# A gated graph network on one core: preparation of coming graphs spread over other turns, first sum on GpSimd, four result buffers, loops written out

## The edit

The preparation of a pair is spread over six turns. In turns counted from the pair's first: statistics 0; moments 1 (was 0, later in the turn); rstd and shift 1 (was 0); first half of the first state 1, second half 2 (was 0 and 1); adjacency tile 2 (as before); high part, low part and transpose 3 (was 2); first sum 5 on GpSimd (was 3, on VectorE). The product of a result with the mask stands at the end of VectorE's turn, behind the low part of the aggregate; it stood between L700 and L708. Results go round four buffers, two of them the freed `n` tiles, where two were used. The loops are written out, so every turn has its own instructions.

```diff
-        y = [adj_in[1][:, 2 * i:2 * i + 2, :].rearrange("p a c -> p (a c)") for i in range(2)]
+        y = [adj_in[1][:, 2 * i:2 * i + 2, :].rearrange("p a c -> p (a c)") for i in range(2)] + [n[0], n[1]]
...
-        def prepared(s, k, stage):
-            if -PREP + stage <= k < GP - PREP + stage:
-                return s + PREP - stage, (k + PREP - stage) % 2
-            start = GSTEPS * group(k) + GP
-            if k >= 0 and start <= k < STEPS - GSTEPS and k % GP == stage:
-                return ((s - start) >> LOG_GP) + GP * (group(k) + 1), 0
+        def prepared(k, stage, later=None):
+            if k < GP:
+                q = k + PREP - stage
+                return (q, q % 2) if 0 <= q < GP else None
+            at = k - GP - (stage if later is None else later)
+            if at >= 0 and at % GSTEPS < GSTEPS - GP and at % GP == 0 and at < STEPS - GSTEPS:
+                return at % GSTEPS // GP + GP * (group(at) + 1), 0
             return None
...
         def run(eng, step):
-            for loop, a, b in STRETCHES:
-                if loop:
-                    with eng.Fori(a // GP, b // GP) as i:
-                        for k in range(GP):
-                            step(i * GP + k, a + k)
-                else:
-                    for s in range(a, b):
-                        step(s, s)
+            for k in range(-PREP, STEPS + 3):
+                step(k)
...
# sync: transpose of the first state
-                if p := prepared(s, k, 2):
+                if p := prepared(k, 2, 3):
...
# scalar: first state, and its high part
-                if p := prepared(s, k, 0 if part == 0 and k >= GP else 1):
+                if p := prepared(k, 1, 1 + part):
...
-                if p := prepared(s, k, 2):
+                if p := prepared(k, 2, 3):
...
# vector
-            def moments_of(s, k):
-                if p := prepared(s, k, 0):
+            def moments_of(k):
+                if p := prepared(k, 0, 1):
...
-                if p := prepared(s, k, 1 if k < GP else 2):
+                if p := prepared(k, 1, 2):
...
                 if k >= GP:
-                    adjacency_tile(s, k)
-                    first_sum(s, k)
+                    moments_of(k)
+                    adjacency_tile(k)
                 if real(k - 1):
-                    minus_n(s, k, *cuts(k - 1)[0])
-                if k >= 0:
-                    moments_of(s, k)
-                masked(s, k)
+                    minus_n(k, *cuts(k - 1)[0])
...
                 if k >= 0:
-                    aggregated_lo(s, k)
+                    aggregated_lo(k)
+                masked(k)
...
# gpsimd
-            def step(s, k):
-                if p := prepared(s, k, 2):
+            def step(k):
+                if k >= GP and (p := prepared(k, 3, 5)):
+                    q, _ = p
+                    wait(pool, s_ht0, 16 * (q + 1))
+                    nc.gpsimd.tensor_tensor(h[:, q, :], hT[:, q, 0, :], hT[:, q, 1, :], ALU.add).then_inc(s_h0, 1)
+                if p := prepared(k, 2, 3):
...
-                if p := prepared(s, k, 0):
+                if p := prepared(k, 0, 1):
...
                 if end(k - 3) and split(k - 3):
-                    o, w = s - 3, (k - 3) % 2
-                    wait(pool, s_ym, end_count(o, k - 3) + 1)
-                    nc.gpsimd.tensor_tensor(y[w], y[w], xs[:, slot(o, k - 3), :, :].rearrange("p c d -> p (c d)"),
-                                            ALU.add).then_inc(s_y, 1)
+                    o, e = k - 3, end_count(k - 3)
+                    wait(pool, s_ym, e + 1)
+                    nc.gpsimd.tensor_tensor(y[e % 4][:, :], y[e % 4][:, :],
+                                            xs[:, slot(o), :, :].rearrange("p c d -> p (c d)"), ALU.add).then_inc(s_y, 1)
```

More of the change, by code:

```diff
@@ L45 @@
 GP = 4
-LOG_GP = GP.bit_length() - 1
 GSTEPS = L * GP
@@ L49 @@
 PREP = 4
[L51 to L54, removed]
 DIRECT = 3
@@ L150, in gnn_program @@
         s_adj_in = sem("adj_in_sem")
-        s_out = [sem(f"out_sent{i}") for i in range(2)]
+        s_out = [sem(f"out_sent{i}") for i in range(len(y))]
         s_out_last = [sem(f"last_out_sent{i}") for i in range(len(LAST))]
@@ L203, in wait @@
         def wait(eng, s, count):
-            if isinstance(count, int) and count <= 0:
+            if count <= 0:
                 return
@@ L212, in group, with slot @@
             return k // GSTEPS
-        def slot(s, k):
-            return (s & (GP - 1)) + GP * group(k)
+        def slot(k):
+            return k % GP + GP * group(k)
         def half(s):
@@ L239, in end, with end_count @@
             return real(k) and k % GSTEPS >= GLAST
-        def end_count(s, k):
-            return s - GLAST * (group(k) + 1)
+        def end_count(k):
+            return k - GLAST * (group(k) + 1)
         def first(k):
             return real(k) and k % GSTEPS < GP
-        def prepared(s, k, stage):
-            if -PREP + stage <= k < GP - PREP + stage:
-                return s + PREP - stage, (k + PREP - stage) % 2
-            start = GSTEPS * group(k) + GP
-            if k >= 0 and start <= k < STEPS - GSTEPS and k % GP == stage:
-                return ((s - start) >> LOG_GP) + GP * (group(k) + 1), 0
+        def prepared(k, stage, later=None):
[5 more added lines that the diff above has]
+                return at % GSTEPS // GP + GP * (group(at) + 1), 0
             return None
@@ L263, in before @@
         def before(q):
-            return q - 1 if isinstance(q, int) and q < GP else q
+            return q - 1 if q < GP else q
         def run(eng, step):
-            for loop, a, b in STRETCHES:
-                if loop:
-                    with eng.Fori(a // GP, b // GP) as i:
-                        for k in range(GP):
-                            step(i * GP + k, a + k)
-                else:
-                    for s in range(a, b):
-                        step(s, s)
+            for k in range(-PREP, STEPS + 3):
+                step(k)
         @block.sync
         def _(sp):
[L280 to L288, removed]
             def to_nodes(pair):
@@ L302, in load_adj, with first_parts @@
                 wait(sp, s_a, before(q))
-                sp.dma_start(adj_in[w][:, :, :], adj_v[pair_of(q)]).then_inc(s_adj_in, 16)
+                sp.dma_start(adj_in[w][:, :, :], adj_v[q]).then_inc(s_adj_in, 16)
             def load_x(q):
                 wait(sp, s_x_in[1], 16 * (q - GP + 2))
-                sp.dma_start(xs[:, pair_of(q), :, :], x_v[pair_of(q)]).then_inc(s_x_in[1], 16)
-            def first_parts(s, k):
-                if p := prepared(s, k, 2):
+                sp.dma_start(xs[:, q, :, :], x_v[q]).then_inc(s_x_in[1], 16)
+            def first_parts(k):
+                if p := prepared(k, 2, 3):
                     q, _ = p
@@ L314, in first_parts @@
                     wait(sp, s_ht0, 16 * q)
-                    to_features(pair_of(q)).then_inc(s_ht0, 16)
-            def step(s, k):
-                if k >= -1 and (p := prepared(s, k, 0)):
+                    to_features(q).then_inc(s_ht0, 16)
+            def step(k):
+                if k >= -1 and (p := prepared(k, 0)):
                     load_adj(*p)
@@ L321, in step @@
                         load_x(p[0] + 1)
-                first_parts(s, k)
+                first_parts(k)
                 if split(k - 1):
-                    o, w = s - 1, (k - 1) % 2
+                    o, w = k - 1, (k - 1) % 2
                     wait(sp, s_lo, o + 1)
                     wait(sp, s_hn[w], 16 * half(o))
-                    to_nodes(slot_of(o, k - 1)).then_inc(s_hn[w], 16)
-                if -PREP + 1 < k < -1 and (p := prepared(s, k, 0)):
+                    to_nodes(slot(o)).then_inc(s_hn[w], 16)
+                if -PREP + 1 < k < -1 and (p := prepared(k, 0)):
                     load_adj(*p)
@@ L332, in step @@
                 if end(k - 3) and split(k - 3):
-                    o, w = s - 3, (k - 3) % 2
-                    e = end_count(o, k - 3)
+                    o, e = k - 3, end_count(k - 3)
                     wait(sp, s_y, e + 1)
-                    sp.dma_start(out_v[slot_of(o, k - 3)], y[w].rearrange("p (c d) -> p c d", c=CH)
-                                 ).then_inc(s_out[w], 16)
+                    sp.dma_start(out_v[slot(o)], y[e % 4][:, :].rearrange("p (c d) -> p c d", c=CH)
+                                 ).then_inc(s_out[e % 4], 16)
                 for i, (o, c0, c1) in enumerate(LAST):
@@ L340, in step @@
                         wait(sp, s_yd, i + 1)
-                        sp.dma_start(out_v[slot(o, o), :, c0:c1, :], y_last[o - (STEPS - DIRECT)][:, c0:c1, :]
+                        sp.dma_start(out_v[slot(o), :, c0:c1, :], y_last[o - (STEPS - DIRECT)][:, c0:c1, :]
                                      ).then_inc(s_out_last[i], 16)
@@ L352, in _ @@
             run(sp, step)
-            for w in range(2):
```

(139 more changed lines are left out.)

## The program it belongs to

```python
A = (adj != 0)                                   # (32, 256, 256)
h = max(layernorm(x), 0)                         # (32, 256, 128)
for l in range(5):
    m   = einsum('bnd,de->bne', h, weight[l])
    agg = einsum('bij,bid->bjd', A, m)
    r = sigmoid(i_r + h_r); z = sigmoid(i_z + h_z)   # i_* from agg @ w_ih.T + b_ih
    n = tanh(i_n + r * h_n)                          # h_* from h @ w_hh.T + b_hh
    h = (1 - z) * n + z * h
out = x + h * nodemask[..., None]
```

## Where the time went without the edit

| what | value |
|---|---|
| time, median of 3 runs | 420.43 us (419.81 to 420.66) |
| the profiled execution's own time | 420.66 us |
| its span | 418.8 us |
| TensorE busy | 395.1 us, 94% |
| VectorE busy | 344.3 us, 82% |
| ScalarE busy | 305.2 us, 73% |
| GpSimd busy | 248.6 us, 59% |
| VectorE's first sum (L694) waiting for the DMA transpose | 16.9 us, 12 times, longest 1.7 |
| GpSimd's low part (L812) waiting for ScalarE's high part | 106.8 us, 53 times, longest 3.3 |
| VectorE's sum of parts (L634) waiting for the store | 1.0 us, once |
| TensorE's weight loads for p_r (L449) waiting for VectorE's low part of the aggregate (L678), from 20 us on | 12.1 us, 20 times |
| z*h on GpSimd (L819) | 80 times, 1344 ns each |
| granted TensorE clock | 1.00 in every stretch of 20 us up to 400 us |

### Its profile

How to read it: one execution, slowest core, us unless ns; L and a number is a source line. 1 busy time by engine, 2 the same in 40 slices (tenths; PEclk the granted TensorE clock), 3 DMA queues, 4 the chain that set the end, 5 groups by cost and what they waited for, 6 DMA issues and landing times.

```text
span 418.8 us, 7765 instructions
## 1 busy us (share of the span) xinstructions
PE 395.1 (94%) x2119; PEld 208.0 (50%) x2119; DVE 344.3 (82%) x658; ACT 305.2 (73%) x489; POOL 248.6 (59%) x225
## 2 busy tenths in 40 slices
PE   4879999999999999999999999999999999999993
PEld 3335555454545554454544554545554555555551
DVE  5999888888898878888898888787889867776677
ACT  4767868696867778787866796878776777677662
POOL 2645656565678556575677665655568754445532
PEclk9999999999999999999999999999999999999997
DMA  7743556345834735353634554544544532322223
GB/s 204 204 92 51 131 74 148 75 125 102 127 75 110 168 77 125 75 125 77 148 65 107 127 110 97 127 117 95 104 87 94 98 62 55 69 53 50 50 52 100
DMA packets 125124, 42.22 MB, mean 101 GB/s; under 512 B 99046, under 2 KB 125100, under 8 KB 125100
## 3 DMA queue, kind: packets, MB, share of 16 engines
q1 hardware_dynamic: 124208, 41.50, 46.5%
q10 hardware_dynamic: 892, 0.43, 0.4%
HBM read 13.34 MB, written 4.19 MB: 42 GB/s over the span
## 4 chain that ended last, share of the span: by engine, by line
PE 53%; DVE 14%; DMA 11%; issue 8%; ACT 7%; POOL 4%; DVEq 1%; SPq 1%; ACTq 0%; POOLq 0%
PE p_agg L419 10%; DMA hT<-hN 9%; PE p_z L451 5%; PE p_z L450 5%; PE p_z L449 5%; PE p_r L449 5%; PE p_r L451 4%; PE p_r L450 4%; POOL hN L792 3%; ACT h L518 3%; PE p_hn L450 3%; PE p_hn L449 3%; PE p_hn L451 3%; DVE ru L767 2%; DVE p_y L700 2%
## 5 line engine op out<-in xcount | busy, mean ns | idle before, releaser
L812 POOL TENSOR_TENSOR hT<-h,hT 128x512 f16<-128x512 f32 x77 | 89.1, 1157 | 106.8 <-ACT hT L556 106.8
L819 POOL TENSOR_TENSOR zh<-z,h 128x512 f32<-128x512 f32 x80 | 107.6, 1344 | 4.4 <-ACT z L560 4.4
L419 PE MATMUL p_agg<-A,hN 128*128 128x256 f16 x640 | 82.9, 273 | 0.2 <-POOL hN L792 0.2
L419 PEld LDWEIGHTS p_agg<-A,hN 128*128 128x128 f16 x640 | 62.5, 98 | 25.0 <-POOL hN L792 0.7
L549 ACT ACTIVATE agg<-p_agg 128x512 f16<-128x512 f32 x80 | 47.7, 596 | 32.0 <-PE p_agg L419 31.6
L560 ACT ACTIVATE z<-p_z,bias_z,scales 128x512 f32<-128x512 f32 x80 | 61.7, 771 | 7.1 <-PE p_z L451 7.1
L719 DVE TENSOR_TENSOR ru<-ru,p_in 128x512 f32<-128x512 f32 (+1 forms) x81 | 54.6, 676 | 14.2 <-PE p_in L451 14.0
L556 ACT ACTIVATE hT<-h 128x512 f16<-128x512 f32 x77 | 48.3, 627 | 23.9 <-DVE h L708 22.2
L543 ACT ACTIVATE ru<-p_r,bias_r,scales 128x512 f32<-128x512 f32 x80 | 60.9, 761 | 0.4 <-PE p_r L451 0.2
L767 DVE SCALAR_TENSOR_TENSOR ru<-p_hn,bias_hn,ru 128x512 f32<-128x512 f32 x80 | 59.2, 741 | 0.5 <-ACT ru L543 0.5
L678 DVE TENSOR_TENSOR agg<-p_agg,agg 128x512 f16<-128x512 f32 x80 | 54.4, 680 | 0.0
(11 more groups left out here) (120 smaller groups left out, 763.2 us busy)
## 6 DMA issues: line engine op xcount, KB each, us to landing
adj_in<-in_adj SPq DMA_DIRECT2D x16, 512.0 KB, 3.8
out<-adj_in SPq DMA_DIRECT2D x15, 256.0 KB, 2.5
xs<-in_x SPq DMA_DIRECT2D x14, 256.0 KB, 3.9
hN<-hT SPq DMA_TRANSPOSE x77, 3.1
xs<-in_x SPq DMA_DIRECT2D x1, 512.0 KB, 3.9
h<-in_L_gnn_weight SPq DMA_DIRECT2D x1, 320.0 KB, 5.2
hT<-hN SPq DMA_TRANSPOSE x16, 3.0
out<-h SPq DMA_DIRECT2D x2, 128.0 KB, 1.8
```

The source lines that it names most:

```text
L419: t = nc.tensor.matmul(p_agg[w][:, b * N:(b + 1) * N], hN[:, pair, part, 2 * b + hf, :], A[:, pair, 2 * b + hf, :], start=(m == 0), stop=( ...
L812: nc.gpsimd.tensor_tensor(hT[:, pair, 1, :], h[:, pair, :], hT[:, pair, 0, :], ALU.subtract).then_inc(s_lo, 1)
L819: nc.gpsimd.tensor_tensor(zh[k % 2][:, :], z[k % 2][:, :], h[:, slot(s, k), :], ALU.mult).then_inc(s_zh, 1)
```

## Timing with the edit

New time over old: 1.0312, so slower.

| what | before | after |
|---|---|---|
| time, median | 420.55 us (4 runs) | 433.36 us (4 runs) |
| ratio to before | 1 | 1.0312, 95% interval 1.0296 to 1.0328 |
| the profiled execution's own time, its span | 420.66, 418.8 us | 434.43, 432.6 us |
| VectorE busy | 344.3 us, 82% | 350.0 us, 81% |
| GpSimd busy | 248.6 us, 59% | 262.1 us, 61% |

What follows compares the result with a forecast made beforehand. The prediction took TensorE to bound the kernel at 4.76 us a turn. With 20 us added by the result turns and 8 us removed from the preparation's cost, it forecast 432.5 us, range 423 to 438.

Steps and rivals of the forecast that it cites:

- ring: In result turns: new state, mask, GpSimd's addition, low part and z*h close a loop over one turn, 6.4 to 6.8 us.
- Free turns: At the end, where no graph is prepared: TensorE's aggregations lie 4.76 us apart, 14 turns in 66.62 us.
- GpSimd's low part: Low part of the last state on GpSimd, between result addition and z*h: taken as 1.16 us.
- a slower z*h: GpSimd's z*h, 1.34 us in the page's mean; slowed, it would bring the 6.4 us up to 6.8.
- Three runs of four result turns: Result turns cost about 1.75 us extra each; each run of four adds 7.0 less 0.9 us of slack.
- the lone result: The single result turn at the kernel's end: adds 1.5 us.
- 8 us come off: Over the 60 turns before the last 14: the change removes nearly all of the 8.7 us excess, taken as 8.
- VectorE's placing of the preparation: VectorE's adjacency tile and first sum push the aggregate's low part behind TensorE: 8.7 us excess over 60 turns.
- unrolled code: Writing out the loops should cost or bring little; no size given.
- GpSimd idles about 3 us in most turns: GpSimd's idle time of about 3 us in most turns has room for the first sum.
- Four result buffers: Result buffers: four of them save the single wait of 1.0 us.
- Should the ring not bind: Strongest opposing case: GpSimd's additions fit its idle time, all 8.7 us are won, 411.7 us; faster was given 0.11.

## Looking back

### Why the prediction was right, and where a step missed

The forecast was 432.5 us (423 to 438), measured were 433.36 us, ratio 1.031 to before (420.55). The main cause of the outcome is one moved line. The product of a result with the mask went from between VectorE's two last state operations to the end of VectorE's turn, while GpSimd kept its queue: addition of x to that result, low part of the last state, z*h. VectorE's next new state needs z*h, so a ring closes over one turn. With the mask put back alone, the changed kernel took 415.9 us; with the mask moved alone, the kernel before took 443.2 us.

- *Free turns, those without preparation and results, are bound by TensorE at 4.76 us.* Right: 66.62 us for the last 14 turns, before and after.
- *The ring takes 6.4 us, up to 6.8.* Right in kind, at the upper end in size: 6.78 us from mask to mask. The term that was set too low is GpSimd's low part, 1.16 us in the sum and 1.61 us measured, as it now runs beside VectorE's sum of a result's two parts, which takes 1.38 in place of 0.68. The upper end had been put down to a slower z*h; that took 1.26 us in the ring.
- *Three runs of four result turns, 6.1 us each, and one alone at 1.5 add 20 us.* The total is close, 21.7 us, in part by luck: each run costs 7.0 us over free turns, more than forecast, and the lone result 0.7, less than half of the forecast.
- *8 us come off, as the change takes away what preparation cost.* In the sum it fits: outside the result turns nothing is lost any more, where the kernel before lost 8.7 us over 60 turns with the results in them. But the gain depends on what stands beside it. With the mask late in both kernels, the rest of the change was worth 9.8 us (443.2 to 433.4); with the mask in its old place in both, 4.7 (420.6 to 415.9).
- *VectorE's placing of the preparation costs the 8.7 us, and unrolled code brings little.* This was wrong in part. With only the loops written out, the kernel before took 417.7 us against 420.6 measured beside it, 2.9 us less. VectorE's first sum adds the two parts of a new pair's state, which a DMA transpose brings. In the loops, register operations stood on the queues between wait and instruction, and this sum waited 1.65 to 1.71 us for the transpose in each of nine turns; written out it waited 1.00 or 1.01 us in seven of them. In one such turn TensorE took 5.39 us with the loop and 4.76 without.
- *GpSimd idles about 3 us in most turns.* That was read too high: in a free turn its one wait is 2.38 us. It did have the room for the first sum, which takes it 1.15 us.
- *Four result buffers save a single wait of 1.0 us for a store.* The wait is gone. It had made one turn 5.44 us long; but with the loops written out and two buffers it did not occur either, so no run shows a gain by the buffers.
- *Should the ring not bind, all 8.7 us are won and the time is 411.7.* This price was wrong. With the ring opened by the mask in its old place, 415.9 us were reached. The result turns then cost 1.3 to 1.6 us per run of four by VectorE's own work, 5.58 us in one turn, as the sum of parts and the mask take up to 1.52 and 1.16 us beside GpSimd there.

With the mask left late and GpSimd's addition moved behind z*h, the kernel took 418.9 us. By that way of taking the loss apart, 14.4 us are GpSimd's queue order, and the other 3.0 of the 17.5 that the moved line costs go with the mask's place on VectorE. The fourth combination, the mask in its old place and the addition behind z*h, was not run, so whether the two parts simply add up is not shown.

So the change consists of a gain of 4.7 us (420.6 to 415.9) and a loss of 17.5 us by the mask's place. Of the gain, the loops written out brought 2.9 by themselves; the other 1.8 are only the difference, for the respread preparation, the first sum on GpSimd and the four buffers together, which were not tried apart.

The trace of the kernel with the late addition shows the contention plainly: GpSimd's low part runs from 120.99 to 122.15, the mask starts at 121.42 and ends at 122.69, 0.54 us after GpSimd's end; GpSimd's z*h then takes 1.72 us where 1.27 is its undisturbed length. The Trainium skill, page "SBUF — State Buffer", section "Who interferes with whom", says that a VectorE instruction with two SBUF inputs contends with a GpSimd instruction that reads SBUF, and that the port pair which they share is an exclusive lock. By that rule, the trace agrees: the two run nearly one behind the other.

### What to carry to other kernels

When an operation is moved within an engine's turn, follow its consumer's queue, not only its own engine: in an in-order queue, everything behind the consumer inherits the wait. Walk once around each ring that the move closes, add up the durations, and compare the sum with the turn of the engine that bounds the kernel. A hole in an engine's timeline is a good place only for work whose consumer isn't ahead of something urgent.

### What the runs showed of the hardware

- VectorE's and GpSimd's two-input operations on 128x512 elements in SBUF lengthen one another. In the changed kernel the sum of a result's parts took 1.38 us at the median beside GpSimd, and 0.68 alone; GpSimd's low part took 1.61 against 1.16. With GpSimd's addition moved behind z*h, the mask took 1.27 to 1.40 against 0.68, and z*h 1.72 against 1.27. VectorE's sum with one input in PSUM (ru + p_in) kept 0.68 beside the same GpSimd work.
- Turns in a hardware loop, four turns a pass and 12 passes in all, cost 2.9 us of 420.6 against the same turns written out, with 7,765 recorded instructions against 6,616. Part of it is seen in the trace: register operations of 0.03 to 0.10 us stand on the queue between a wait and its instruction, and a hand-over between engines on this path took 0.21 to 0.27 us, where two of the same took 0.02 and 0.08 written out. The Trainium skill, page "Runtime: NRT & Kernel Launch", section "Instruction fetch mechanics", says that a taken branch can stall on the fetch of its target; no run here shows such a fetch on the path.
- TensorE's granted clock was 0.54, the lower level, for 3.7 us in the profiled execution of the changed kernel, after 1.5 us of idle time near 29 us, and 1.00 in that of the kernel before, with the same idle time there. The execution with the lower clock was 1.1 us longer than the median of the other three of its kernel; over the whole execution its granted clock was 0.988, theirs 0.993 to 0.995.
